# Four streams of steps, each engine in an order of its own, in a hybrid of convolution and attention on one core

**Profile.** One profiled execution on the slowest core, in us unless ns is written; L12 is line 12 of the kernel. 1 busy time (PEld: TensorE's weight loads), 2 busy tenths in 40 slices (PEclk: granted clock), 3 DMA queues, 4 the chain that ended last, 5 costly groups with the idle time before them and its releaser, 6 DMA issues.

```text
span 1279.9 us, 9350 instructions
## 1 busy us (share of the span) xinstructions
PE 885.5 (69%) x3243; PEld 440.4 (34%) x3243; DVE 684.8 (54%) x1207; ACT 335.5 (26%) x824; POOL 121.1 (9%) x99
## 2 busy tenths in 40 slices
PE   0596628897975269897965359897975368975455
PEld 0132214363323134363323125354323134652233
DVE  3467563126883852336792962235793742328543
ACT  0000214311104335421104235411103347212233
POOL 2000015001000015001000015001000013010000
PEclk9997858898997569899996569799995678857555
DMA  9784143123520142122530052113430000000000
GB/s 341 250 293 148 54 134 119 51 67 99 181 83 12 38 148 70 50 66 96 174 105 13 16 157 82 50 50 110 159 123 0 0 1 1 1 14 0 0 1 12
DMA packets 32190, 107.81 MB, mean 84 GB/s; under 512 B 5560, under 2 KB 6656, under 8 KB 32128
## 3 DMA queue, kind: packets, MB, share of 16 engines
q1 hardware_dynamic: 26544, 94.95, 22.6%
q10 hardware_dynamic: 5584, 12.12, 2.8%
HBM read 102.33 MB, written 4.72 MB: 84 GB/s over the span
## 4 chain that ended last, share of the span: by engine, by line
PE 50%; DVE 32%; ACT 8%; issue 5%; DMA 4%; SPq 0%; POOL 0%; ACTq 0%; DVEq 0%; POOLq 0%
PE px L377 13%; DVE arena L1062 11%; DVE ring L1044 4%; PE pb L437 4%; PE pb L480 3%; DMA ring<-pool_dram 3%; PE pa L466 2%; PE pc L578 2%; PE pb L481 2%; PE pc L603 2%; PE pb L502 1%; ACT arena L772 1%; PE pa L400 1%; PE pb L498 1%; DVE ln L1003 1%
## 5 line engine op out<-in xcount | busy, mean ns | idle before, releaser
L377 PE MATMUL px<-ring,wsym 128*96 128x512 f32 x624 | 317.3, 648 | 103.9 <-DVE ring L1044 103.9
L1044 DVE TENSOR_TENSOR ring<-rep,ring 128x1024 f32<-128x1024 f32 x156 | 193.2, 1253 | 37.3 <-DMA ring<-pool_dram 35.5
L377 PEld LDWEIGHTS px<-ring,wsym 128*96 128x96 f32 x624 | 102.0, 174 | 283.4 <-issue 162.9
L1062 DVE SCALAR_TENSOR_TENSOR arena<-arena,cols 128x1024 f32<-128x1024 f32 (+1 forms) x160 | 187.9, 1175 | 3.2
L1102 DVE TENSOR_TENSOR arena<-pa,k_tri 128x256 f32<-128x256 f32 x64 | 27.2, 425 | 164.8 <-PE pa L466 164.8
L1381 POOL TENSOR_TENSOR arena<-arena 128x384 f32<-128x384 f32 x64 | 72.6, 1141 | 126.2 <-ACT arena L762 126.2
L437 PE MATMUL pb<-w_dt,arena 128*128 128x384 f32 x128 | 59.8, 551 | 0.0
L559 PE MATMUL pa<-arena,w_c 128*96 128x512 f32 x48 | 33.6, 840 | 35.5 <-ACT arena L838 35.5
L838 ACT ACTIVATE arena<-arena,derived 128x1024 f32<-128x1024 f32 x12 | 14.9, 1240 | 158.8 <-DVE arena L1062 158.8
L613 PE MATMUL pc<-k_id,XN 128*96 128x128 f32 x64 | 22.5, 430 | 41.0 <-ACT XN L709 40.7
L709 ACT ACTIVATE XN<-XT,ln 128x96 f32<-128x96 f32 x128 | 47.5, 455 | 7.4 <-DVE ln L1016 7.3
(11 more groups left out here) (228 smaller groups left out, 1264.3 us busy)
## 6 DMA issues: line engine op xcount, KB each, us to landing
ring<-pool_dram SPq DMA_DIRECT2D x156, 512.0 KB, 4.1
rep<-pool_dram SPq DMA_DIRECT2D x12, 512.0 KB, 5.7
pool_dram<-pooled SPq DMA_DIRECT2D x24, 128.0 KB, 2.4
rep<-pool_dram SPq DMA_DIRECT2D x8, 256.0 KB, 8.0
wsym<-pair_w_dram ACTq DMA_DIRECT2D x3, 624.0 KB, 5.6
arena<-pair_m_dram ACTq DMA_DIRECT2D x3, 624.0 KB, 6.7
arena<-pair_wt_dram ACTq DMA_DIRECT2D x3, 624.0 KB, 7.8
arena<-pair_mt_dram ACTq DMA_DIRECT2D x3, 624.0 KB, 8.8
```

The lines of the kernel that those rows point to most:

```text
L377: last = mm(px[0:C, cs], wsym[:, t * C:(t + 1) * C], slot(n)[:, cs], start=(t == 0), stop=(t == NPAIR - 1), skip_group_check=True)
L1044: v.tensor_tensor(slot(n), row(rep, PAIRS[t][1]), slot(n), mul).then_inc(ev["pair_pp"], 1)
L1062: ins = v.scalar_tensor_tensor(img(acc), src, w, img(acc), mul, add)
```

**Old kernel.**

- time, median of 3 runs: 1276.49 us (1266.28 to 1299.99)
- profiled execution: its own time: 1281.7 us
- profiled execution: span: 1279.9 us
- mean granted TensorE clock: 0.806 of full speed
- TensorE matmul busy: 885.5 us (69%), 3243 instructions
- VectorE busy: 684.8 us (54%), 1207 instructions
- ScalarE busy: 335.5 us (26%), 824 instructions
- GpSimd busy: 121.1 us (9%), 99 instructions
- chain that ended last: PE 50%, DVE 32%, ACT 8%, issue 5%, DMA 4%
- DMA moved: 107.81 MB, mean 84 GB/s

**Computes.**

```python
# layer 0: box mean p of the normed image (tokens l, channels c), then a bilinear form of pairs of channels
t = einsum('nlc,ocd->nlod', p, weight * mask);  y = einsum('nlod,nld->nlo', t, p) + bias
x = x + y
# layer 1: E = 192 channels; depthwise 3x3, then a scan in four directions
xz = einsum('bchw,oc->bohw', gn(x), in_proj_w); xi, z = split(xz, 2)
xi = silu(conv3x3_depthwise(xi))
xs = [xi by rows, the same reversed, xi by columns, the same reversed]
dlt, b, c = projections of xs;  dlt = softplus(dlt @ dt_proj)
phi = exp(-cumsum(dlt * A_log))
h = phi * cumsum(dlt * b * xs / (phi + 1e-12));  y = sum_n(h * c) + Ds
ys = y1 + y2 + y3 + y4                  # y3, y4 put back from columns to rows
u = layer_norm(ys) * z
t = relu(bn(u @ c1)); t = relu(bn(conv3x3_depthwise(t))); t = t @ c3
x = x + t + t * sigmoid(se(mean(t)))
# layers 2 and 3, on tokens
t = t + attention_without_softmax(ln(t));  t = t + ffn_fp8(ln(t))
```

**Patch.**

- The work is four streams on each engine: 0 is layer 1 up to its scan, 1 is the rest of layer 1, 2 is layers 2 and 3, 3 is layer 0 of the images after the first. Each stream goes over all images. A string for each engine names, step by step, which stream goes next; the three strings differ. So the rest of layer 1 of one image, and the start of the next image, can be mixed.
- `x0` becomes two tiles that images use in turn; `xa` and the copy into it go.
- y3 + y4 are made token by token (tokens on partitions), in three matmuls for each chunk instead of six. They go to DRAM in eight stores for an image and come back in row order in two loads; VectorE adds them as it takes the row outputs out of PSUM, in place of ScalarE's copy, and the two matmuls against the identity for each chunk go.
- Layer 0 has 37 pair tiles instead of 39, the last of 96 rows.
- The projections use `px` in place of `pa` and `pb`, one output at a time, and c3 and se use `pc`; buffers in the arena are laid out anew.

```diff
+ORDERS = {
+    "pe":
+        "1000000000000003033333333300000000000000000000000000000000000000000000300300000000000000003300000000"
+        "0000333311311311133331333333333331333333333333101001102200222222222222002022200220020220220303333333"
...
+        def lay(engine, *streams):
+            for c in order(engine):
+                next(streams[int(c)], None)
...
+        def each(*parts, first=0):
+            for s in range(first, NB):
+                for part in parts:
+                    yield from part(s)
...
-            for s in range(NB):
-                sample(s, beside(s))
-            run(layers23(NB - 1))
+            lay("pe", each(layer1_in, layer1_scan, layer1_choose), each(layer1_out, layer1_end), each(layers23), each(layer0, first=1))
...
-DIAG = [[[(Q * j + p // 4, Q * j + (p // 4 + 4 * t + p % 4) % Q) for p in range(128)] for t in range(5)] for j in range(3)]
+DIAG = [[[(Q * j + p // 4, Q * j + (p // 4 + 4 * t + p % 4) % Q) for p in range(128)] for t in range(4)] for j in range(3)]
+LAST = [(p, p // Q * Q + (p + Q // 2) % Q) for p in range(C)]
...
-        x0 = sb("x0", [C, L])
+        x0 = [sb("x0", [C, L]), sb("x1", [C, L])]
...
-                    for dst, e in ((pb[:, o:o + CH], slice(0, 128)), (pb[0:EB, o + 256:o + 256 + CH], slice(128, E))):
-                        for b in range(2):
-                            mm(dst, VT[:, NCH + c, b, e], g[:, b, :], start=(b == 0), stop=False)
-                        last = mm(dst, HS[64:128, c, e], chunk(T_c[64:128, :], c), start=False, stop=True)
...
-                    mm(y, g[:, 0, :], VT[:, c, 0, :], start=True, stop=False)
-                    mm(y[:, 0:128], chunk(y34[0], c), KC["k_id"][:, :], start=False, stop=False, skip_group_check=True)
-                    mm(y[:, 128:E], chunk(y34[1], c), KC["k_id"][0:EB, 0:EB], start=False, stop=False, skip_group_check=True)
-                    mm(y, chunk(T_c[0:64, :], c), HS[0:64, c, :], start=False, stop=False)
-                    mm(y, g[:, 1, :], VT[:, c, 1, :], start=False, stop=True).then_inc(ev["w_y"], 1)
...
+                    mm(y, g[:, 0, :], VT[:, turn * NCH + c, 0, :], start=True, stop=False)
+                    mm(y, chunk(T_c[d, :], c), HS[d, c, :], start=False, stop=False)
+                    mm(y, g[:, 1, :], VT[:, turn * NCH + c, 1, :], start=False, stop=True).then_inc(ev["w_y"], 1)
...
+                def store(c):
+                    act.wait_ge(ev["w_o"], s * NCH + c + 1)
+                    to = y_dram.rearrange("(h w) e -> w h e", w=HW)
+                    act.dma_start(to[4 * c:4 * c + 4, :, :], Y34[:, c, :]).then_inc(ev["y_out"], 16)
...
+                act.wait_ge(ev["y_out"], (s + 1) * NCH * 16)
+                for h in range(2):
+                    part = y_dram[h * HL:(h + 1) * HL, :].rearrange("(c p) e -> p c e", p=CH)
+                    act.dma_start(Y34n[:, 4 * h:4 * h + 4, :], part).then_inc(ev["y_in"], 16)
...
+                    v.tensor_tensor(YS[:, c, :], pb[:, o:o + E], Y34n[:, c, :], add).then_inc(ev["n_o"], 1)
```

More of the change, by code:

```diff
@@ L119, with order, hybrid_kernel @@
+def order(engine):
+    return ORDERS[engine]
 SETUP = 16 * (len([n for n, _, _ in WEIGHTS if not n.startswith("pair")]) + len(CONSTS) - 1)
-def hybrid_kernel(nc, x_dram, out_dram, pool_dram, w, k):
+def hybrid_kernel(nc, x_dram, out_dram, pool_dram, y_dram, w, k):
     with ExitStack() as ctx:
@@ L164, in hybrid_kernel @@
         arena = sb("arena", [128, 25 * L])
[L166 to L187, removed]
+        def lay(engine, *streams):
+            for c in order(engine):
+                next(streams[int(c)], None)
+            assert all(next(stream, None) is None for stream in streams), engine
         def run(part):
@@ L228, in hybrid_kernel @@
         DLT = rows(18.5, 1.5).rearrange("p (i d e) -> p i d e", i=4, d=2)
-        y34 = [rows(20), rows(21, 1, EB)]
+        Y34, Y34n = (rows(i, 1.5).rearrange("p (c e) -> p c e", c=NCH) for i in (20, 21.5))
         YS = rows(23, 1.5).rearrange("p (c e) -> p c e", c=NCH)
         u = z
-        t3 = rows(15, 1, C)
+        t3 = rows(17.5, 1, C)
         s_x, s_u, s_t, s_D, s_Dp, s_V, s_S, s_a, s_q, s_g = (rows(6 + i) for i in range(10))
@@ L236, in hybrid_kernel @@
         yn = [rows(17.5), rows(18.5, 1, EB)]
+        xn = rows(12, 1, C)
         dsum, mv, st = tiny[:, 24:40], stats[:, 80:96].rearrange("p (c t) -> p c t", t=2), stats[:, 32:80]
@@ L262, in tap, with whole @@
             return pad[:, t // 3:t // 3 + n, t % 3:t % 3 + HW]
-        conv_acc, conv_sig = [rows(9), rows(10, 0.5)], [rows(13), rows(14, 0.5)]
-        c2_acc = [rows(10 + m) for m in range(3)]
+        def whole(T, h):
+            return T[64:128, :].rearrange("p (w h) -> p h w", h=HW)[:, h * HW // 2:(h + 1) * HW // 2, :]
+        conv_acc, conv_sig = [rows(15), rows(19.5, 0.5)], [rows(21), rows(24.5, 0.5)]
+        c2_acc = [rows(10), rows(11), rows(17.5)]
         C1 = C + 1
@@ L338, in spread @@
                         src = pool_rows(4 * Q + 2 * (n - 8), [0, 2 * Q], [L, 2])
-                    else:
-                        src = pool_rows(2 * Q * ((n - 24) // 5) + 4 * ((n - 24) % 5), [L, Q], [L, 4])
-                    sp.dma_start(slot(m), src).then_inc(ev[f"ring{m % NRING}"], 16)
+                    elif n < 36:
+                        src = pool_rows(2 * Q * ((n - 24) // 4) + 4 * ((n - 24) % 4), [L, Q], [L, 4])
+                    else:
+                        src = pool_rows(Q // 2, [2 * Q * L, 3], [L, Q])
+                    sp.dma_start(slot(m, len(PAIRS[n][0])), src).then_inc(ev[f"ring{m % NRING}"], 16)
             spread(0)
-            move(1)
-            for s in range(NB):
+            sp.wait_ge(ev["setup"], 1)
+            load(1)
+            for s in range(1, NB):
+                spread(s)
                 if s + 1 < NB:
-                    spread(s + 1)
-                if s + 2 < NB:
-                    move(s + 2)
+                    sp.wait_ge(ev["l1_out"], s)
+                    load(s + 1)
             sp.wait_ge(ev["out_dma"], NB * 16)
@@ L357, in group_norm @@
             def group_norm(g, s):
+                if g == "g0" and s:
+                    pe.wait_ge(ev["tb_wh"], s * 2)
+                    pe.wait_ge(ev["tc_sb"], s * 2)
                 pe.wait_ge(ev[g + "_sum"], s + 1)
-                p, t = g_psum[g], g_tiny[g]
+                p, t = px, g_tiny[g]
                 mm(p[0:C, 0:1], KC["k_grp"][:, :], t[:, 0:1], start=True, stop=True).then_inc(ev[g + "_mean"], 1)
@@ L390, in layer1_in, with project @@
                 pe.wait_ge(ev["g1_xn"], s + 1)
+                def project(i, m):
+                    if i:
+                        pe.wait_ge(ev["in_copied"], s * 4 + i)
+                    for h, cs in halves:
+                        last = mm(px[0:m, cs], W["w_in"][:, i * 128:i * 128 + m], full(12)[:, cs], start=True, stop=True)
+                    last.then_inc(ev["inproj"], 1)
                 if s:
                     pe.wait_ge(ev["xn_zero"], s)
[L393 to L402, removed]
-                yield "in"
-                yield from parts("conv", 9)
-                yield from parts("convb", 9)
-                yield from parts("proj", 2)
+                project(0, 128)
+                yield "in"
+                project(1, 128)
+                yield "in"
+                project(2, 128)
+                yield "in"
+                project(3, EB)
+                yield "in"
+                pe.wait_ge(ev["in_copied"], s * 4 + 4)
                 pe.wait_ge(ev["xi_done"], s * 3 + 3)
@@ L409, in layer1_in, with layer1_scan @@
                     for t in range(2):
-                        mm(ps3[t][:, cs], W["w_xp"][:, t * 128:(t + 1) * 128], xi[0][:, cs], start=True, stop=False)
-                        mm(ps3[t][:, cs], W["w_xp"][:, 256 + t * 128:256 + (t + 1) * 128], full(3)[:, cs],
+                        if h:
+                            pe.wait_ge(ev[("tb_wh", "tc_sb")[t]], s * 2 + 1)
+                        mm(P0[t], W["w_xp"][:, t * 128:(t + 1) * 128], xi[0][:, cs], start=True, stop=False)
+                        mm(P0[t], W["w_xp"][:, 256 + t * 128:256 + (t + 1) * 128], full(3)[:, cs],
                            start=False, stop=True).then_inc(ev["proj"], 1)
-                yield from parts("proj", 4)
+                    yield "proj"
+            def layer1_scan(s):
                 for i in range(TURNS):
@@ L532, in layer1_out @@
             def layer1_out(s):
-                yield from parts("ln", 4)
+                yield "ln"
                 for c in range(NCH):
@@ L540, in layer1_out @@
                         last.then_inc(ev["lm_tr"], 1)
+                    if c % 2:
                         yield "ln"
-                yield from parts("ln", 2)
                 for m in range(3):
@@ L574, in attention @@
                 k, wait = 2 * s + i - 2, pe.wait_ge
-                yield from parts("l23", 4)
+                yield "l23"
                 for c in range(NCH):
```

(77 more changed lines are left out.)

358 lines of the change are left out of this document (187 added, 171 removed).

**Estimate beforehand.** The bound changes with the stage: TensorE in turns and outputs, VectorE in the second depthwise convolution, nothing in the next image's convolution. Sum: 1276 - 28 - 10 - 80 + 12 = 1170 us, range 1095 to 1240 us.

**Effect.** Faster: a run takes 8.9% less time than it did.

The kernel after takes 1161.05 us (median of 4 runs, 1152.3 to 1177.22) against 1273.76 us before (median of 4; the 1276.49 us above is that of three of them): a ratio of 0.911, with a 95% interval of 0.902 to 0.920. The profiled execution is the slowest of the four (1177.22 us, span 1175.4 us), so small differences between its stretches and those of others, and the clock of a single stage in it, aren't read alone.

A forecast was written before the change was run, and what follows sets the result against it.

The forecast's parts named there:

- the trip through DRAM: Column outputs' way through DRAM, once for an image: 2 to 4 us of TensorE standing each, about 12 us added in all.
- The term for the order: Pair tiles beside the convolutions and images mixed at their ends: better fill at three handovers, about 80 us less.
- The reason given for the first convolution: Next image's convolution: nothing is full (TensorE 21.07, VectorE 39.32 of 52 us), only layers 2 and 3 beside it.
- The tiles went to the second convolution, as said: Pair tiles that stood beside the full stages can stand beside the convolutions; counted within the order's 80 us.
- The handover: End of one image mixed with the start of the next: 25 to 30 us from each of three handovers.
- The term for the matmuls against the identity: Matmuls of 14.0 and 15.6 us go from a stretch that TensorE fills: about 28 us less.
- The term for two tiles fewer: Two of 39 pair tiles go, 16 us of TensorE: about 10 us of it on the path.
- The rival: Engines stand at unready steps, 15 us lost in each image, handovers win nothing: about 1300 us; slower by over 2%, 0.07.

**Why the prediction was right, and which of its terms were not.**

The total was right: 1170 us was said, with 1095 to 1240 us, and 1161 us was measured. The main cause is the order of the steps. With the new outputs and 37 tiles in the old order the kernel took 1286.84 us, 1.0% more than before; with the new order on top of the same two parts it took 1161.05 us. That the total came so near is in part luck: the order brought more than the 80 us given to it, and the outputs, the trip through DRAM and the tiles, together given 26 us, brought nothing when tried in the old order.

- **The term for the order (80 us, a better fill at three handovers from image to image) was too small.** It is 126 us between those two kernels (ratios to before of 1.010 and 0.911), with the second `x0` tile and the new buffers that came with the order and were not tried alone. About half of it is where layer 0 and layers 2 and 3 stand beside the stages of layer 1. With two lines of rates changed in the kernel before, so that they stand about where the new orders put them, it took 1216 us instead of 1279; with the line for layer 0 alone, 1244 us. The Trainium skill, in "Perfetto Trace Analysis", section Optimization Strategy, says that where the most contended engine changes over time, interleaving those regimes may help. Both kernels here interleave; these runs show that the place of the steps decides what it brings, as the 63 us of those two lines came from places alone.
- **The reason given for the first convolution was the wrong way round.** The prediction read its stage as empty (TensorE 21 and VectorE 39 of 52 us, with only layers 2 and 3 beside it) and to be filled better. It was the chain of VectorE that was long there, and the stage gained by having less put into it, and steps that were ready. In the second image VectorE stood 19.7 us at three steps of layers 2 and 3, not all of which lengthened the stage, and did 8 us of layer 0, which the prediction had missed there, among its own taps. With layer 0's work moved out and other steps of layers 2 and 3 there (9.4 us of VectorE's work instead of 13.9), the stage fell from 67.9 to 45.7 us in a kernel with the old common order: VectorE was busy 12.2 us less and idle 10.0 us less. In the kernel after, the stage is 20.9 us shorter, with 7.4 us less busy and 13.5 us less idle. A low busy share beside a chain of dependent steps need not be room for another chain on the same in-order engines: here each step of it that wasn't ready also held up what stood behind it.
- **The tiles went to the second convolution, as said, but that stage was not free.** In the second image 12 tiles there became 24, and it grew from 45.7 to 62.5 us. The turns, states, norm and c1 fell from 106.4 to 84.4 us, and the outputs rose from 56.8 to 63.2 us. Together these stages took as long as before, and held more of layers 2 and 3 (26.0 us of VectorE's work instead of 16.4).
- **The handover** is a part of its own, but a small one: when the next image's first steps were put behind the gate again, the kernel took 1180 us instead of 1161, 19 us for three handovers. The stretch from the gated sum of one image to the projection of the next fell from 15.6 us to nothing: 7.8 us of it by this, the rest by where layers 2 and 3 stand, as it is 7.3 to 7.5 us in the old order with their rates changed.
- **The term for the matmuls against the identity (28 us) less the trip (12 us) was too large.** With the old outputs in the new order the kernel took 1166 us, which can't be told from 1161 us. Without the trip, but with the new outputs, it took 1148 us: about 18 us are gained by the new outputs and about 13 us given back to the trip, numbers that are near the runs' spread. The trip was sized about right; the matmuls were not. Why isn't shown. In the profile of the kernel after, the second image's output stage had 90 matmul instructions fewer and went from 56.9 to 63.2 us, at a granted clock of 0.66 instead of 1.00, but with the old outputs in the new order that clock ran from 0.67 to 1.00 over the images, too.
- **The term for two tiles fewer (10 us)** was not tried alone. With the new outputs, in the old order, the two together were worth nothing.
- **The rival** was a fixed order in which engines stand at steps that aren't ready, most of all at the trip through DRAM. Such standing shows in the old order, where VectorE waited 21.8 us for the loads in four images and the kernel was 1.0% slower; the new order puts other steps there, VectorE waits 10.5 us, and the trip costs about 13 us in all, not 15 us in each image.

**What to carry to other kernels.**

Where several chains of work share in-order engines, find the stage whose own chain is the longest, and take from it, on the engine that carries it, the steps of other chains that have to wait there for a result; put work without such waits (here the pair tiles) where it holds up no result, and price it by the engine that bounds that stage: with 12 more tiles VectorE's work in the second convolution rose by 15.6 us, and the stage grew by 16.8 us. Try the places first, by a line of rates: here two lines gave 63 us, about half of what the rewritten order gave. And look at the granted clock of a stage before a removed matmul is priced by its duration there: here the same outputs took 60.6 us in one image, at 0.73, and 45.8 us in the next, at 1.00.

**What the runs showed of the hardware.**

The same pair of matmul instructions (128x192, f32, L524) takes 0.59 us or 1.01 us within one output stage of the kernel after. These are the timeline's rows of two of them, 2.3 us apart (start and length in us):

```profile
468.42 0.59 PE L524 MATMUL pb<-arena 128*128 128x192 f32 x2
...
470.71 1.01 PE L524 MATMUL pb<-arena 128*128 128x192 f32 x2
```

The granted clock was the full one, 2.4 GHz, for the first, and from 470.00 us on half of it, 1.2 GHz, for the second. At the lower clock a chunk takes 3.54 us in place of 1.98 us, and TensorE's busy time in the stage is higher than before the change (58.96 us in place of 54.52) while it has 90 matmul instructions fewer.

Full work did not bring the clock back. In the second image's outputs it fell at 504.13 us, after 17 us at the full clock, and stayed at half to the end of the stage; in the last image's TensorE was busy for 30.72 us on end at half clock (windows, with the granted clock third from the end):

```profile
487.07:504.13 17.06, 15.49 (x88) 8.58 (x88) 8.82 (x15) 5.22 (x11) 0.00 (x0) 1.00 0.40 131
504.13:530.10 25.97, 23.92 (x62) 12.90 (x60) 7.48 (x18) 0.00 (x0) 0.00 (x0) 0.50 0.07 22
...
978.59:1009.31 30.72, 30.72 (x109) 18.55 (x110) 10.44 (x33) 9.69 (x25) 0.00 (x0) 0.50 0.08 24
```

Nor does the chain of states ahead of the stage settle it: in this image the states had a mean of 0.63 and the outputs 0.66, in the last image the states had 1.00 and the outputs 0.58. The Trainium skill says of this in "TensorE: Matmul & The Clock Gate", section "What's actually happening", that "the default state is throttled, and activity releases the throttle". The trace shows the two levels, 0.59 and 1.01 us; that activity releases the lower one it doesn't show here, with 30.72 us of work at half clock. What sets the clock of this stage stays open. In the kernel without the trip the second image's output stage was granted 0.73 and took 60.6 us, the third's 1.00 and 45.8 us. So a busy time of TensorE is to be read with its clock beside it: a stage that looks bound by TensorE may be one that was granted the lower clock.
